# First pass on TensorE: the first part of the second product moves behind five pairs of the next panel's first product

## What was changed

Only the list `SECOND_AFTER` is changed. Its entry `at` is the number of parts of the panel in front that follow pair `at`. The parts followed pairs 2 to 7 one each and pairs 8 and 9 two each; now they follow pairs 4 and 5 one each and pairs 6 to 9 two each. So the first part stood behind three pairs (0, 1, 2) and now stands behind five (0 to 4): the list has four leading zeros, and the fifth pair is issued ahead of the part that its entry asks for. The order of the pairs, the order of the parts and the amount of work are as before.

```diff
 TAKEN_SECOND = [("loaded", 0, 0), ("loaded", 1, 0), ("made", 0, 0), ("made", 0, 2), ("loaded", 2, 0),
                 ("loaded", 3, 0), ("made", 1, 0), ("made", 1, 2), ("made", 2, 0), ("made", 2, 2)]
-SECOND_AFTER = [0, 0, 1, 1, 1, 1, 1, 1, 2, 2]
+SECOND_AFTER = [0, 0, 0, 0, 1, 1, 2, 2, 2, 2]
```

## The computation

```python
# first layer
u = par_u[0] * par_u[1] * (diag_u[:, None] * ego_u @ W_u) + ego_u
i = par_i[0] * par_i[1] * (diag_i[:, None] * ego_i @ W_i) + ego_i
e = jnp.concatenate([u, i], axis=0)
h = adj @ (adj.T @ e)
out = layernorm(h) * ln_gamma + ln_beta + res
x = _layernorm(x + out)
# second layer
h = jnp.tanh(jnp.concatenate([X, tcol], axis=1) @ W1 + b1)
XB = X @ B.T
u_comm = Wt @ XB - jnp.sum(Wt, axis=1, keepdims=True) * XB      # Wt is adj
x = _layernorm(x + h @ W2 + b2 + u_comm)
```

## Baseline

| | before |
|---|---|
| time, median of 3 | 597.15 us (597.14 to 598.19) |
| the profiled execution: its time, its span | 599.06 us, 597.3 us |
| TensorE busy | 563.8 us, 94% |
| VectorE busy | 385.4 us, 65% |
| ScalarE busy | 274.3 us, 46% |
| GpSimd busy | 302.7 us, 51% |
| granted TensorE clock, mean | 0.995 of full speed |
| DMA | 235.44 MB, mean 394 GB/s |

### One profiled run, no edit

How to read it: one execution, slowest core, us unless ns; L and a number is a source line. 1 busy time by engine, 2 the same in 40 slices (tenths; PEclk the granted TensorE clock), 3 DMA queues, 4 the chain that set the end, 5 groups by cost and what they waited for, 6 DMA issues and landing times. The chain is left out here.

```text
span 597.3 us, 10245 instructions
## 1 busy us (share of the span) xinstructions
PE 563.8 (94%) x3406; PEld 258.0 (43%) x3406; DVE 385.4 (65%) x767; ACT 274.3 (46%) x498; POOL 302.7 (51%) x529
## 2 busy tenths in 40 slices
PE   3979899999999999999999999999999999999885
PEld 3845444444454444455444444333332333333232
DVE  0998888898888898888889886478841210000027
ACT  2775776666786666777666575210112200000011
POOL 0786776666786666777666678200005791000005
PEclk9989999999999999999999999999999999999998
DMA  8899999999999999999999996779999999999992
GB/s 312 324 423 417 417 416 418 416 418 417 416 419 420 416 418 418 418 418 419 418 418 418 417 418 223 278 304 424 421 420 422 421 420 422 421 420 422 420 406 92
DMA packets 39199, 235.44 MB, mean 394 GB/s; under 512 B 4480, under 2 KB 4864, under 8 KB 15872
## 3 DMA queue, kind: packets, MB, share of 16 engines
q1 hardware_dynamic: 38736, 234.67, 96.0%
q10 hardware_dynamic: 432, 0.38, 0.2%
HBM read 233.73 MB, written 1.31 MB: 394 GB/s over the span
## 5 line engine op out<-in xcount | busy, mean ns | idle before, releaser
L488 POOL COPY scratch<-scratch 32x512 f32<-32x512 f32 x363 | 236.7, 652 | 87.3 <-PE bank_v L903 26.5
L559 ACT COPY scratch<-scratch 32x512 f32<-32x512 f32 x366 | 225.5, 616 | 19.0 <-DVE scratch L684 12.5
L944 PE MATMUL acc<-ring,y_sb 128*64 128x512 f32 x800 | 200.2, 597 | 6.7 <-DVE y_sb L729 5.7
L981 PE MATMUL acc<-ring,scratch 128*64 128x512 f32 x768 | 170.2, 595 | 3.1 <-DMA ring<-in_adj 1.7
L684 DVE STREAM_TRANSPOSE scratch<-ring 128x2048 f32<-128x2048 f32 x60 | 138.7, 2311 | 32.1 <-DMA ring<-in_adj 28.1
L697 DVE COPY scratch<-scratch 32x512 f32<-32x512 f32 x231 | 134.9, 584 | 3.4
L903 PE MATMUL bank_a<-scratch,e_ht 128*64 128x256 f32 x800 | 101.5, 382 | 3.3 <-POOL scratch L488 3.3
L981 PEld LDWEIGHTS acc<-ring,scratch 128*64 128x64 f32 x768 | 53.4, 137 | 111.6 <-issue 103.0
L903 PE MATMUL bank_v<-scratch,e_ht 128*64 128x256 f32 x800 | 99.4, 379 | 1.0 <-POOL scratch L488 1.0
L903 PEld LDWEIGHTS bank_a<-scratch,e_ht 128*64 128x64 f32 x800 | 59.6, 138 | 65.3 <-issue 45.1
L903 PEld LDWEIGHTS bank_v<-scratch,e_ht 128*64 128x64 f32 x800 | 58.5, 137 | 60.0 <-issue 39.1
(11 more groups left out here) (81 smaller groups left out, 230.2 us busy)
## 6 DMA issues: line engine op xcount, KB each, us to landing
ring<-in_adj SPq DMA_DIRECT2D x176, 1024.0 KB, 15.9
scratch<-in_adj_rows SPq DMA_DIRECT2D x80, 512.0 KB, 13.0
scratch<-in_adj SPq DMA_DIRECT2D x4, 1024.0 KB, 7.6
ring<-in_x SPq DMA_DIRECT2D x1, 1280.0 KB, 7.3
out_rows<-e_ht SPq DMA_DIRECT2D x5, 256.0 KB, 2.0
scratch<-in_x SPq DMA_DIRECT2D x1, 1024.0 KB, 4.7
scratch<-in_x SPq DMA_DIRECT2D x1, 256.0 KB, 2.7
columns_sb<-in_columns ACTq DMA_DIRECT2D x1, 181.0 KB, 10.0
```

What stands on the lines that cost most here:

```text
L488: last = nc.gpsimd.tensor_copy(quadrant_column(made_unit(n), r, q), quadrant_column(blocks_of(n), q, r))
L559: last = nc.scalar.copy(quadrant_column(made_unit(n), r, q), quadrant_column(blocks_of(n), q, r))
L944: last = pe.matmul(acc[h * D:(h + 1) * D, c, :], y_sb[:, f * D:(f + 1) * D], piece(u, c, f, h), start=first and f == 0, stop=False, skip_g ...
L981: last = pe.matmul(acc[h * D:(h + 1) * D, c, :], weights[:, f * D:(f + 1) * D], early_piece(c, f, h) if early else piece(u, c, f, h), star ...
```

## Measured

Slower: a run takes 0.96% more time than it did.

The changed kernel is slower: 603.25 us, median of 5 (602.41 to 604.98), against 597.15 us (596.96 to 599.77). The medians lie 6.1 us apart. The ratio is 1.0096, 95% interval 1.0071 to 1.012, which is 4.2 to 7.2 us. So the two traces show only 3.3 us of the 6.1 us.

A forecast was written before the change was run, and what follows sets the result against it. TensorE, almost always busy, was taken to bound the first pass: a 0.77 us stall less 0.21 us saved, 0.56 us over 19 panels, 10.6 us, cut to 9.5 us for early panels, giving 606.6 us, range 601.5 to 613.5.

The forecast's parts named there:

- The fifth pair asks too early: First pass, each panel: the fifth pair, reading the second made unit, comes two slots earlier and asks 1.97 us too early.
- The other way that the prediction named: Copies feeding the fifth pair move earlier too; only the y_sb wait goes, about half kept: 595.2 us; chance of faster 0.06.
- VectorE gives part of it back: VectorE's addition could start up to 1.30 us earlier, its transfer wait shrinking; 1.2 us counted against the 1.97 us.
- The size of the gap: Stall ahead of the fifth pair: 1.97 us too early less 1.2 us given back, 0.77 us a panel.
- What the old order wasted: Old wait for y_sb ahead of the first part, 0.21 us a panel, which the change takes away.
- The sum: 0.56 us a panel over 19 panels, 10.6 us, taken as 9.5 us; likeliest 606.6 us, slower 0.88.
- taking something off for the early panels: Some early panels are paced by transfers anyway, so 9.5 us is taken instead of 10.6 us.
- Behind the last sum: Later work starts from the first pass's end and should shift with it; no separate size given.
- Gains over the old order: Removing the y_sb wait alone gives 0.21 x 19 = 4 us, about half kept with transfers nearly saturated; faster 0.06.

## Looking back

### Why the prediction was right in direction and too large

The main cause: TensorE now stalls once in each panel of the first pass, in front of the fifth pair of the first product, because that pair reads the panel's second made unit and now comes two slots earlier, ahead of the last block copies for it. Call the time of one pair or one part, 0.86 us, a slot. In the panel whose first pair starts at 220.54 us the fifth pair's turn is at 220.54 + 4 x 0.86 = 223.98, and it starts at 224.53, 0.05 us behind VectorE's last copy: the stall is 0.55 us. The part behind it starts 0.06 us late, so a panel takes 17.81 us: twenty slots and 0.61 us of waiting. The old panels of the same stretch took 17.52 us. With a loaded pair in the fifth place, and every part of the second product where the change puts it, the kernel took 596.61 us (ratio to before 0.9995): the loss hangs on what the fifth pair reads, and not on where the parts stand. With the first part behind four pairs instead of five it took 597.88 us (1.0023). With three of the sixteen copies of that unit left out, the changed order took 599.56 us, with a stall of 0.28 us, and the old order 598.56 us.

Point by point:

- **The fifth pair asks too early: right.** It was forecast from the old timeline, where the unit's last copy ended at 223.89 and the pair's weight load followed at 223.94. The other way that the prediction named, that the copies move as far as the pair and only a wait goes, didn't happen: the pair's turn moved 1.7 us and the copies 1.2 us.
- **VectorE gives part of it back: right, in size too.** VectorE's addition stood 1.67 us behind the start of ScalarE's copy of the sum before and stands 0.47 us behind it now, 1.20 us earlier; 1.2 us was taken. The reason was right as well: from 40 to 360 us its waiting for transfers fell from 28.1 to 0.8 us.
- **The size of the gap: mis-sized.** The prediction let the unit come free at 224.28, where the fifth pair's matmul started in the old order, said that the old order had nothing to spare there, and found the unit wanted 1.97 us earlier. But that matmul started when its turn came: three slots behind the first part, which started at 221.65, is 224.23. Its weights went in at 223.94, so 0.34 us were to spare. From 223.94 to the new turn, four slots behind the panel's first pair (218.80 + 4 x 0.86 = 222.24), is 1.70 us; less 1.2 us is 0.50 us, against 0.55 us measured and 0.77 us forecast.
- **What the old order wasted: too small.** The old order's wait for `y_sb`, ahead of the first part, was read as 0.21 us with a slot of 0.88 us. The old panel took 17.52 us against twenty slots, 17.2 us, so 0.32 us of waiting went away. Both errors push the same way: 0.61 - 0.32 = 0.29 us a panel, where 0.56 us was forecast.
- **The sum: too large.** 9.5 us was forecast, 606.6 us; the medians are 6.1 us apart, 603.25 against 597.15 us (ratio 1.0096, interval 1.0071 to 1.012). 19 x 0.29 us would be 5.5 us, but the panels were not all alike. From 76 to 165 us the old ones took 17.69 us in the mean and lost only 0.12 us each, so taking something off for the early panels was right. One old panel, from 340 us on, took 18.42 us; just ahead of it VectorE had waited 2.4 us for a transfer, instead of 1.4 us. The four other kernels that ran show such a panel too, of 18.26 to 18.53 us; the changed one has none. Why it is longer is open. So the last panel's sum is copied at 376.15 us before and at 379.27 us after, only 3.1 us apart.
- **What the two traces hide: their starts.** In the first 36 us, before the order matters, the old trace moved 336 GB/s and the changed one 365 GB/s: 1.0 MB, an estimated 2.5 us at 418 GB/s. Of the five traces without the full stall, the two with such a slow start took 598.74 and 599.06 us and the other three 596.59 to 596.91 us. The trace with a loaded pair in the fifth place started like the changed one (364 GB/s) and copies its last sum at 374.16 us, 5.1 us earlier. So with equal starts the first pass holds 5.1 us of the loss; the rest of the 6.1 us was not located. Behind the last sum both kernels take the same time (221.2 and 221.3 us), as the prediction had it.
- **Gains over the old order: rightly held small, and the reason is transfers.** A panel's transfers are 5 x 1024 KB and 4 x 512 KB, 7.34 MB; at the 418 GB/s of the profile that is 17.56 us, just the old panel. TensorE alone needs 17.2 us. With the first part behind four pairs four early panels did run 17.21 to 17.22 us apart, and then fell back to 17.5 us with VectorE waiting for a landing; with a loaded pair in the fifth place it was the same. So the old order's 0.32 us was not won by order alone, and as an estimate from these numbers a panel's waits cost time only beyond about 0.36 us (17.56 - 17.2).

The Trainium skill, in DMA: Bandwidth & Descriptors, section "Where 436 GB/s comes from", gives 435.2 GB/s as the ceiling of the 16 ports by which a core's transfers reach SBUF, and says that between HBM and SBUF the HBM side, about 358 GB/s, binds. As estimates from that page a panel's transfers would take 16.9 us by the first figure, below TensorE's 17.2 us, and 20.5 us by the second. By the first, an order with no waits would have won about 0.3 us a panel. This case's traces lie between the two, at 417 to 418 GB/s from 55 to 340 us with the DMA engines busy throughout; the measurement decides, and transfers are the pace of the old order.

### What to carry to other kernels

When work is moved later in an interleaved order, what stood behind it moves earlier: look up what each of those operations reads and when that was last written, as here the fifth pair's block copies and not the part that was moved. Take the free slack of an operand from the end of its last writer and the weight load behind it, not from the start of the matmul, which may only have waited its turn. And if two resources are within 2% of each other (here 17.2 us of TensorE and 17.56 us of transfers a panel), removing a wait on one may win nothing, as here, while a new wait costs only what goes beyond the difference. Before two traces are subtracted, look whether they differ ahead of the place where the change can act.

### What the runs showed of the hardware

- A matmul need not trail its weight load by a fixed time. In the old order the fifth pair's weights went in at 223.94 and the matmul started at 224.28; when TensorE was stalled, both are recorded at 224.53, 0.05 us behind the copy they waited for. Pairs that waited for nothing had 0.43 us between the two (222.13 and 222.56). The 0.34 us was the rest of the slot ahead: the part in front had started at 223.43, and 223.43 + 0.86 = 224.29.
- Transfers kept their rate where the consumer slowed down: a panel of the changed kernel needs only 7.34 MB / 17.81 us = 412 GB/s, and the profile still shows 417 to 418 GB/s from 55 to 340 us. What is moved beyond the need can only be a growing lead, and VectorE's waits for transfers shrink accordingly: 0.39, 0.26 and 0.17 us in three panels from 64 to 100 us, and none behind them up to 360 us. (The median from issue to landing of a piece was 15.9 us before and 13.4 us after.)
